# Closing merge of a two-layer graph attention network: loads issued from the edge stage, small operations done once for all blocks, division moved into the factors

## What was changed

In layer 1's edge stage SyncE issues three more loads after the last of its resets: all own rows of the table, all input rows and the bias, each into a buffer of its own that holds all 49 windows. The merge loads nothing. The operations on one value per node and head run once for all 49 windows (392 elements per partition), and there the two factors are multiplied by the reciprocal of the denominator. The denominator is computed from the sums directly. Per block there remain two multiplications in place (sums by the first factor, own rows by the second), their sum into one of two result buffers, the bias, and relu with the input; the scaling of the next block stands between the join and the bias of this one. The function `merge` is replaced by `finish`; blank lines and the removed lines of `merge` are left out below.

```diff
--- before.py
+++ after.py
@@ -712,6 +712,10 @@
             if edge:
                 kit.retire(sp, t.over)
             run(sp, load)
+            if not edge:
+                sp.dma_start(t.own1[:, :, :], lay.table.rearrange("(w p) d -> p w d", p=P)).then_inc(t.last_in, 16)
+                sp.dma_start(t.x1[:, :].rearrange("p (w d) -> p w d", d=D), lay.x_in.rearrange("(w p) d -> p w d", p=P)).then_inc(t.last_in, 16)
+                sp.dma_start(t.bias1[:, :], bc(io.bias1, P, D)).then_inc(t.last_in, 16)
 
         @block.scalar
         def _(act):
@@ -1580,239 +1584,111 @@
-def merge(nc, kit, io, t, lay):
...
+def finish(nc, kit, io, t, lay):
+    H, C, R, RW, VW = lay.H, lay.C, lay.R, lay.RW, lay.VW
     with ExitStack() as ctx:
         def sb(name, shape):
+            return kit.sb("f_" + name, shape, F32, ctx)
         def sem(name):
+            return kit.sem("f_" + name)
+        raw, sl, seen, old, new, den = (sb(k, [P, WINDOWS, H]) for k in ("raw", "sl", "seen", "old", "new", "den"))
+        down, fac = sb("down", [P, 2, WINDOWS, H]), sb("fac", [P, 2, WINDOWS, H])
+        res = [sb(f"res{i}", [P, CH, D]) for i in range(2)]
+        acc = t.acc[:, :].rearrange("p (w v) -> p w v", v=VW)
+        sums = acc[:, :, 0:RW].rearrange("p w (h r) -> p w h r", r=R)
+        own = t.own1[:, :, :].rearrange("p w (h r) -> p w h r", r=R)
+        a_dst = lay.dst_table[:, :].rearrange("p (w h) -> p w h", h=H)
+        vec, grown = sem("vec"), sem("grown")
+        scaled, looped, joined, biased = sem("scaled"), sem("looped"), sem("joined"), sem("biased")
+        made, stored = sem("made"), [sem("stored_even"), sem("stored_odd")]
+        SCORE, DOWN, ALPHA = 2, 7, 12
         block = ctx.enter_context(nc.Block())
+        def chunk(r):
+            return slice(r * CH, (r + 1) * CH)
         @block.sync
         def _(sp):
+            for r in range(CHUNKS):
+                sp.wait_ge(made, r + 1)
+                at, full = r * CH * P, CH if r < CHUNKS - 1 else CH - 1
+                sp.dma_start(io.out[at:at + full * P, :].rearrange("(w p) d -> p w d", p=P), res[r % 2][:, 0:full, :]).then_inc(stored[r % 2], 16)
+            sp.dma_start(io.out[NODES - LASTW:NODES, :], res[(CHUNKS - 1) % 2][0:LASTW, CH - 1, :]).then_inc(stored[(CHUNKS - 1) % 2], 16)
+            for e in range(2):
+                sp.wait_ge(stored[e], 16 * ((CHUNKS + 1 - e) // 2 + (1 if (CHUNKS - 1) % 2 == e else 0)))
         @block.scalar
         def _(act):
+            act.wait_ge(vec, DOWN)
+            act.activation(fac[:, :, :, :], down[:, :, :, :], ACT.Exp).then_inc(grown, 1)
         @block.vector
         def _(dve):
+            n = [0]
+            def step(ins, wait=True):
+                n[0] += 1
+                ins.then_inc(vec, 1)
+                if wait:
+                    dve.wait_ge(vec, n[0])
+            def factors():
+                dve.wait_ge(t.last_in, 16 * 3)
+                step(dve.tensor_tensor(raw[:, :, :], own[:, :, :, C], a_dst, ALU.add))
+                step(dve.scalar_tensor_tensor(sl[:, :, :], raw[:, :, :], SLOPE, raw[:, :, :], ALU.mult, ALU.max), False)
+                assert n[0] == SCORE
                 step(dve.tensor_scalar(seen[:, :, :], sums[:, :, :, C], 0.5, BIG, ALU.is_gt, ALU.mult))
+                step(dve.scalar_tensor_tensor(old[:, :, :], seen[:, :, :], -BIG, acc[:, :, RW:RW + H], ALU.add, ALU.add))
                 step(dve.tensor_tensor(new[:, :, :], old[:, :, :], sl[:, :, :], ALU.max))
                 step(dve.tensor_tensor(down[:, 0], old[:, :, :], new[:, :, :], ALU.subtract), False)
                 step(dve.tensor_tensor(down[:, 1], sl[:, :, :], new[:, :, :], ALU.subtract), False)
+                assert n[0] == DOWN
+                dve.wait_ge(grown, 1)
+                step(dve.tensor_tensor(den[:, :, :], sums[:, :, :, C], fac[:, 0], ALU.mult))
+                step(dve.tensor_tensor(den[:, :, :], den[:, :, :], fac[:, 1], ALU.add))
                 step(dve.tensor_scalar(den[:, :, :], den[:, :, :], 1e-16, None, ALU.add))
                 step(dve.reciprocal(den[:, :, :], den[:, :, :]))
+                step(dve.tensor_tensor(fac[:, :, :, :], fac[:, :, :, :], bc(den[:, :, :].unsqueeze(1), P, 2, WINDOWS, H), ALU.mult))
+                assert n[0] == ALPHA
+            def wide(i, r):
+                return bc(fac[:, i, chunk(r), :].unsqueeze(3), P, CH, H, C)
+            def scale(r):
+                a, b = sums[:, chunk(r), :, 0:C], own[:, chunk(r), :, 0:C]
+                dve.tensor_tensor(a, a, wide(0, r), ALU.mult).then_inc(scaled, 1)
+                dve.tensor_tensor(b, b, wide(1, r), ALU.mult).then_inc(looped, 1)
+            def join(r):
+                out = res[r % 2]
+                if r >= 2:
+                    dve.wait_ge(stored[r % 2], 16 * (r // 2))
+                dve.wait_ge(scaled, r + 1)
+                dve.wait_ge(looped, r + 1)
+                dve.tensor_tensor(out[:, :, :].rearrange("p w (h c) -> p w h c", c=C), sums[:, chunk(r), :, 0:C],
+                                  own[:, chunk(r), :, 0:C], ALU.add).then_inc(joined, 1)
+            def add_bias(r):
+                dve.wait_ge(joined, r + 1)
+                dve.tensor_tensor(res[r % 2][:, :, :], res[r % 2][:, :, :], bc(t.bias1[:, :].unsqueeze(1), P, CH, D), ALU.add).then_inc(biased, 1)
+            def add_input(r):
+                dve.wait_ge(biased, r + 1)
+                flat = res[r % 2][:, :, :].rearrange("p w d -> p (w d)")
+                dve.scalar_tensor_tensor(flat, flat, 0.0, t.x1[:, r * CH * D:(r + 1) * CH * D], ALU.max, ALU.add).then_inc(made, 1)
+            factors()
+            scale(0)
+            for r in range(CHUNKS):
+                join(r)
+                if r + 1 < CHUNKS:
+                    scale(r + 1)
+                add_bias(r)
+                add_input(r)
@@ -1861,9 +1737,10 @@
             middle(nc, kit, io, t, l0, l1)
         kit.reuse()
         t.acc = kit.sb("acc1", [P, WINDOWS * l1.VW])
+        t.own1, t.x1 = kit.sb("own1", [P, WINDOWS, l1.RW]), kit.sb("x1_rows", [P, WINDOWS * D])
+        t.bias1, t.last_in = kit.sb("bias1", [P, D]), kit.sem("last_in")
         edges(nc, kit, io, t, l1)
-        l1.bias_out = io.bias1
-        merge(nc, kit, io, t, l1)
+        finish(nc, kit, io, t, l1)
 
 
 def kernel(**inputs):
```

More of the change, by code:

```diff
@@ L1580, in _ @@
                     stage_rows(i)
-def merge(nc, kit, io, t, lay):
[L1585 to L1588, removed]
+def finish(nc, kit, io, t, lay):
+    H, C, R, RW, VW = lay.H, lay.C, lay.R, lay.RW, lay.VW
     with ExitStack() as ctx:
         def sb(name, shape):
-            return kit.sb(n + name, shape, F32, ctx)
+            return kit.sb("f_" + name, shape, F32, ctx)
         def sem(name):
[L1594 to L1629, removed]
@@ L1630, in merge @@
+        a_dst = lay.dst_table[:, :].rearrange("p (w h) -> p w h", h=H)
[3 more added lines that the diff above has]
+        SCORE, DOWN, ALPHA = 2, 7, 12
         block = ctx.enter_context(nc.Block())
+        def chunk(r):
+            return slice(r * CH, (r + 1) * CH)
         @block.sync
         def _(sp):
-            sp.dma_start(bias[:, :], bc(lay.bias_out, P, D)).then_inc(loaded, 16)
@@ L1726, in _ @@
+            act.wait_ge(vec, DOWN)
+            act.activation(fac[:, :, :, :], down[:, :, :, :], ACT.Exp).then_inc(grown, 1)
         @block.vector
         def _(dve):
[L1728 to L1749, removed]
-                    ins.then_inc(vec, 1)
-                    if wait:
-                        dve.wait_ge(vec, r * DONE + k[0])
-                a = sums_of(r)
-                dst = lay.dst_table[:, bass.ds(r * CH * DW, CH * DW)].rearrange("p (w v) -> p w v", v=DW)
-                sums = a[:, :, 0:RW].rearrange("p w (h r) -> p w h r", r=R)
-                own4 = own[:, :, :].rearrange("p w (h r) -> p w h r", r=R)
-                if edge:
-                    dve.wait_ge(own_in[slot], 16 * (turn + 1))
-                    dve.wait_ge(ee_ready, r + 1)
-                    for i in range(3):
-                        w = slice(3 * i, min(3 * i + 3, CH))
-                        c = (w.stop - w.start) * RW
-                        step(dve.tensor_tensor(mes[:, w, :].rearrange("p w v -> p (w v)"), ee[i][:, 0:c],
-                                               own[:, w, :].rearrange("p w v -> p (w v)"), ALU.add), i == 2)
-                    step(dve.tensor_tensor(mes[:, :, :], mes[:, :, :], dst, ALU.add), False)
-                    assert k[0] == MES
-                    if not last:
-                        mean_attributes(r + 1)
-                    dve.wait_ge(act_done, r * 2 + 1)
-                    pos4 = pos[:, :, :].rearrange("p (w h) c -> p w h c", h=H)
-                    step(dve.tensor_tensor(pos4, pos4, bc(t.att08[:, :, 0:C].unsqueeze(1), P, CH, H, C), ALU.mult))
-                    step(dve.tensor_reduce(raw[:, :, :].rearrange("p w h -> p (w h)"), pos[:, :, :], AX, ALU.add))
```

(40 more changed lines are left out.)

## The computation

```python
def _L1_gnn_ref(x, edge_index, W, att_src, att_dst, bias):
    xw = (x @ W).reshape(N, HEADS, OUT_C)
    loops = jnp.arange(N, dtype=edge_index.dtype)
    src = jnp.concatenate([edge_index[0], loops])
    dst = jnp.concatenate([edge_index[1], loops])
    a_s = jnp.einsum('nhc,hc->nh', xw, att_src)
    a_d = jnp.einsum('nhc,hc->nh', xw, att_dst)
    e = a_s[src] + a_d[dst]
    e = jnp.where(e > 0, e, NEG_SLOPE * e)
    emax = jax.ops.segment_max(e, dst, num_segments=N)
    p = jnp.exp(e - emax[dst])
    denom = jax.ops.segment_sum(p, dst, num_segments=N)
    alpha = p / (denom[dst] + 1e-16)
    out = jax.ops.segment_sum(xw[src] * alpha[:, :, None], dst, num_segments=N)
    out = out.reshape(N, HEADS * OUT_C) + bias
    return jax.nn.relu(out)
...
h = jnp.maximum(_layernorm(x, axis=-1), 0.0)
x = x + _L1_gnn_ref(h, edge_index, L1_gnn_W, L1_gnn_att_src, L1_gnn_att_dst, L1_gnn_bias)
return x
```

## Baseline

| what | value |
|---|---|
| time, median of 3 runs | 4499.53 us |
| profiled execution, its own time | 4501.12 us |
| profiled execution, its span | 4499.4 us |
| busy over the span | PE 74%, VectorE 71%, GpSimd 71%, ScalarE 65% |
| HBM traffic, mean | 85 GB/s |
| traffic in the slices of the edge stage of layer 1 | 59 to 60 GB/s |

### Profiler output for the unedited kernel

One profiled execution on the slowest core, in us unless ns is written; L12 is line 12 of the kernel. 1 busy time (PEld: TensorE's weight loads), 2 busy tenths in 40 slices (PEclk: granted clock), 3 DMA queues, 4 the chain that ended last, 5 costly groups with the idle time before them and its releaser, 6 DMA issues. The chain is left out here.

```text
span 4499.4 us, 104400 instructions
## 1 busy us (share of the span) xinstructions
PE 3338.0 (74%) x22476; PEld 2893.3 (64%) x22477; DVE 3216.5 (71%) x9860; ACT 2912.4 (65%) x8454; POOL 3178.7 (71%) x3294
## 2 busy tenths in 40 slices
PE   5889998998999998999835666666666666666662
PEld 3788887888888887888734555555555555555541
DVE  4788888888888888888765656555556555565557
ACT  3877777777777777777356656666656666666660
POOL 1777777777777777777417777777777777777771
PEclk8999999999999999999866878777778777777775
DMA  4444444444444444444332222222222222222223
GB/s 100 113 109 111 112 111 108 113 110 110 111 110 112 110 109 112 111 110 113 74 85 60 60 59 60 60 59 59 60 59 60 59 60 59 60 60 60 59 59 90
DMA packets 456705, 384.06 MB, mean 85 GB/s; under 512 B 308419, under 2 KB 401318, under 8 KB 456458
## 3 DMA queue, kind: packets, MB, share of 16 engines
q0 software_dynamic: 106256, 232.59, 23.0%
q1 hardware_dynamic: 349482, 146.10, 13.2%
q10 hardware_dynamic: 720, 3.21, 0.2%
HBM read 367.45 MB, written 14.15 MB: 85 GB/s over the span
## 5 line engine op out<-in xcount | busy, mean ns | idle before, releaser
L670 POOL DMA_INDIRECT gatv_rows<-table,src_k x1614 | 1579.5, 979 | 492.9 <-issue 458.8
L670 POOL DMA_INDIRECT gat_rows<-table,src_k x1614 | 1531.9, 949 | 492.9 <-issue 466.1
L840 PE MATMUL gatv_msg<-we,gatv_attrT 128*128 128x132 f32 x3540 | 744.6, 292 | 108.4 <-ACT gatv_hotT L758 70.2
L882 PE MATMUL gatv_agg<-gatv_val,gatv_hot 128*128 128x201 f32 x3540 | 709.2, 336 | 7.4 <-DVE acc L1092 6.3
L882 PE MATMUL gat_agg<-gat_val,gat_hot 128*128 128x144 f32 x3540 | 692.7, 345 | 1.6 <-DVE acc L1092 1.6
L842 PE MATMUL gatv_msg<-xr,gatv_hotT 128*128 x3540 | 691.6, 277 | 0.0
L840 PEld LDWEIGHTS gatv_msg<-we,gatv_attrT 128*128 128x128 f32 x3540 | 536.7, 190 | 193.5 <-ACT gatv_hotT L758 88.2
L758 ACT ACTIVATE gat_hotT<-gat_hotT_ps 128x384 bf16<-128x384 f32 x590 | 283.6, 481 | 561.8 <-PE gat_hotT_ps L817 559.5
L882 PEld LDWEIGHTS gat_agg<-gat_val,gat_hot 128*128 128x128 f32 x3540 | 624.7, 245 | 5.5 <-issue 2.3
L740 ACT ACTIVATE gat_hot<-iota,gat_place 128x128 f32<-128x128 f32 x1770 | 577.5, 390 | 70.0 <-PE gat_agg L882 59.0
L763 ACT ACTIVATE gatv_mes<-gatv_mes 128x384 f32<-128x384 f32 x590 | 308.2, 522 | 474.9 <-DVE gatv_mes L953 451.5
(11 more groups left out here) (269 smaller groups left out, 6025.2 us busy)
## 6 DMA issues: line engine op xcount, KB each, us to landing
gatv_attrT<-in_attrT SPq DMA_DIRECT2D x590, 96.0 KB
gatv_val<-in_attr SPq DMA_DIRECT2D x590, 96.0 KB
gatv_rows<-table,src_k POOLq DMA_INDIRECT x1614
gat_rows<-table,src_k POOLq DMA_INDIRECT x1614
gat_res<-resets_r SPq DMA_DIRECT2D x118, 60.5 KB
gatv_res<-resets_r SPq DMA_DIRECT2D x118, 30.2 KB
gatm_own<-table POOLq DMA_DIRECT2D x7, 476.0 KB, 4.3
m_own<-table SPq DMA_DIRECT2D x7, 462.0 KB, 7.2
```

The lines of the kernel that those rows point to most:

```text
L670: pool.indirect_dma_start(rows[:, at:at + RW], None, lay.table, bass.IndirectOffsetOnAxis(t.src_k[:, group * GS + j:group * GS + j + 1], 0 ...
L840: pe.matmul(out, attrT[q][:, j * P:(j + 1) * P], t.we[:, :, :].rearrange("k h r -> k (h r)"), start=True, stop=False)
L882: ins = pe.matmul(agg[q % 2][:, 0:VW], hot[c.slot][:, s, :], val[c.slot][:, s, :], start=j == 0, stop=j == GS - 1)
```

## Forecast, written ahead of the run

VectorE was taken to bound the closing merge: 22.4 us less work and about 6.8 less waiting, together 29, gave about 4470 us. About 3 us of edge-stage loss and 1 of buffer waits made it 4474, range 4462 to 4487.

## Timing with the edit

The kernel now needs 0.58% less time.

The changed kernel takes 4469.47 us, the median of 6 runs (4461.32 to 4475.71), against 4494.88 us before in 6 runs: a ratio of 0.9942, 95% interval 0.9931 to 0.9953, so 25.4 us less. The slowest run of the changed kernel is still faster than the fastest before (4490.46). The profiled executions differ by as much: a span of 4473.9 us against 4499.4.

The account below looks back on a forecast made before the run.

Parts of the forecast that it names:

- The work of the merge: Closing merge, VectorE's operations: 71.2 us become 48.8, which is 22.4 less.
- the small operations: Closing merge: done once on 392 elements for all blocks, some 10.3 us in all.
- the five wide operations that stay: Closing merge, each block: two scalings, join, bias, input at 1.09 us each; 7 x 5.5 = 38.5 us.
- The wait for the first load: Start of the closing merge: the wait goes because the rows should be there already, saving about 6.8 us.
- The loss in the edge stage: End of the edge stage: slower landings of the gathers beside the early loads may cost about 3 us.
- The loads of 6.6 MB: Edge stage, after SyncE's last resets: at the best rate seen, 305 GB/s, they need 22 us.
- Waits for the two result buffers: Closing merge, stores: about 5.5 us before a buffer is wanted, so small waits, perhaps 1 us in all.
- The strongest way to the other side: Edge stage and merge: loads delay gathers or land late (57 us), wide operations slow; about 4510 us, chance of slower 0.04.

## Afterwards

### Why the prediction held

The main cause of the 25.4 us is that VectorE, which bounds the closing merge, has less to do there: the merge's work takes 47.2 us in place of 71.2, 24.0 us less. A run shows it: with the same early loads in front of the old merge the kernel took 4494.2 us, so putting the new merge in its place brought 24.7 us. The early loads take away another 7.0 us of waiting (0.3 in place of 7.3), and the same loads make the edge stage end 5.5 us later: 24.0 + 7.0 - 5.5 = 25.5 in the profiled executions.

- **The work of the merge was forecast as 71.2 us turned into 48.8; it became 47.2.** Putting the division alone back into the blocks brought 6.9 us back, so that is its share: seven wide operations of 1.1 us against one of 0.98. The other 17.1 us are not split by a run. The traces place about 15 of them in the small operations: before, the 71.2 us held 46.2 us of wide operations and so 25.0 of small ones and hand-overs, eleven small ones (one of them ScalarE's exponential) in each of seven blocks; after, they take 10.9 once, of which 1.0 is the multiplication by the reciprocal that the division's share already counts. The last 2 us are the five wide operations that stay: 36.3 us for all blocks, where 7 x 5.5 = 38.5 were forecast and the same five took 38.6 before. The traces show where that comes from: the next block's scalings stand between this block's join and its bias, and operations that do not wait for one another follow at 1.00 us where dependent ones need 1.12.
- **The small operations were forecast at 10.3 us and took 10.9.** The three that read one value in every 17 (the score and the denominator's sum among the rows) took 0.80 to 0.84 us instead of 0.57; one that reads a dense row with a constant took 0.37. The Trainium skill, "VectorE: DVE Perf Modes", section "The TRN2 errata — SBUF-src ops pay a fixed extra latency per instruction", gives (N + 151) / 0.96 ns for a float32 addition of two tensors; the trace agrees for dense operands (566 ns for 392 elements, 976 for 784, 1084 to 1092 for 896).
- **The wait for the first load was forecast to save 6.8 us and saved 7.0.** By themselves the early loads gave nothing that can be measured: under the old merge the time was 4494.2 us against 4495.3. With the new merge and the three loads moved to its start, VectorE waited 25.0 us instead of 7.3, and 8 of the 25 us were left (4487.2 us). The forecast did not say that the new merge would lose so much without the early loads. Of those 25.0 us about 11 are not the merge's need: its first operation reads only the own rows, which had landed 13.5 us after their issue, but the kernel waits for the input rows and the bias too. By an estimate from these landings, a kernel without early loads that waits for each load by itself would keep 17 to 19 of the 25 us; no run shows it.
- **The loss in the edge stage was forecast as about 3 us; it was 5.5.** This is the term that was mis-sized. The loads of 6.6 MB were put at 22 us, at 305 GB/s; they took 29 us beside the gathers, and 25 to 26 where no gather ran beside them. The guess at how far the gathers would be slowed was too low: GpSimd paused three times for 2 to 3 us, and the last gather went out 7.1 us later, of which 1.6 did not reach the end of the stage. With the loads held back until the last gather had landed, no pause was left and the last gather came as early as before the change; and in all three kernels with early loads it was late by 7.1 to 7.3 us, with either merge. So the bulk loads are the cause. How much of that reaches the end of the stage went with TensorE's granted clock (as a share of full speed) behind the last gather: at a mean of 0.81 in the changed kernel (0.67 before) the last accumulation ended 5.5 us later, at 0.65 in the other two 7.1 and 8.0 us later. So the 5.5 holds some luck of this one trace. The Trainium skill, "DMA: Bandwidth & Descriptors", section "Issuing engines are not separate DMA queues", says that transfers issued from SyncE and GpSimd run on the same 16 DMA engines and interleave; the trace agrees: the loads of SyncE's queue and the gathers of GpSimd's shared them at a DMA share of 0.99 to 1.00 of their time, and the gathers slowed down without stopping.
- **Waits for the two result buffers were forecast at up to 1 us; there were none to speak of** (0.1 us in seven blocks).
- **The strongest way to the other side**, that the loads take 57 us and land late, did not come: the whole traffic rose to about 300 GB/s while they ran, against the 115 GB/s of the old merge, which was the rate at which that merge asked for rows and not a limit of the engines.

That 25.5 us were forecast and 25.4 measured is luck: no term was exact, and the smaller merge, the absent waits and the larger loss of the edge stage cancel. The loss alone differs by 2.5 us between the three traces with early loads. The forecast time of 4474 us lies 4.5 us above the measured 4469.47, since it was counted from 4499.53, the median of three runs, and the six runs before the change that stand beside the result have a median of 4494.88.

What stays open: how the 17 us of the merge split exactly, and why the granted clock at the end of the edge stage differs between kernels that do the same work there. Why a pause comes only at every second group of gathers can be read from the kernel, though no run tests it. GpSimd issues the three gathers of a group and then waits until the group before has landed. Where no bulk load ran beside them that wait cost nothing: with the loads held back, the last gather had landed 4.2 us after its issue. Beside the loads a group had landed only some 7 us after its last issue, by an estimate from the ends of the pauses, so GpSimd paused; and the pause gave the group just issued the time to land as well.

### What to carry to other kernels

Where small operations are repeated per block at a cost that is mostly fixed, do them once over all blocks. They then need their inputs for all blocks at the start, so plan load and operation as one change, and let the first operation wait only for what it reads (that last step is an estimate here and was not run). A bulk load put under an earlier stage was not free here, because that stage gathers: it cost 5.5 to 8.0 us of the stage for the 7 of waiting that it hid. Started behind the last gather, it delayed no gather; that fits if what is left of the stage is no shorter than the load (here some 25 us each). To judge a change of a few microseconds at the end of a long program, measure each stage from a point that both kernels share, not from the start of the span.

### What the runs showed of the hardware

- A read of one float32 in every 68 bytes costs: 0.84 us for 392 elements against 0.57 dense. The Trainium skill, "SBUF — State Buffer", section "Door 1: The DMA port swizzle", says that each access that crosses to a new 16-byte line of SBUF pays a penalty; the trace agrees. The operation with constants took 0.80 us where a dense one took 0.37, but it applies two arithmetic steps and the dense one applies one, so that difference is not shown to be the step's alone.
- SyncE's own queue was held up by its large loads: after the 3.4 MB load had been issued, the issue of the next load took 11.0 us and that of the 64 KB bias 12.3 us. Nothing waited behind them in the changed kernel; with the loads at the start of the merge, VectorE's first operation waited for that bias.
- The same 30 matmuls at the end of the edge stage took 4.25 us in four of the six profiled kernels and 6.55 to 6.57 in two, at granted clocks of 1.00 and of 0.62 to 0.69 in their stretch, which moves a span by 2.3 us. In one of those two no bulk load ran at the same time.
